# Eight separate groups of softmax sums in the last attention unit of a transformer layer

## The diff under test

In the last unit (`unit == NU`) the fourth pair gets a group and a slot of its own, by `add_pair`, and TensorE sums eight groups there. All other units stay as they are. The semaphore counts that the engines wait for follow from that.

```diff
+        def joins(unit, j):
+            return j == LONG and unit < NU
+
-        def added(kt, half):
+        def added(unit, kt, half):
             j = kt // 2
+            if unit == NU:
+                return 2 * j + half + 1
             return 2 * j + half + 1 + (2 * (kt % 2) if j == LONG else 2 if j > LONG else 0)
-        def group_of(j):
-            return j if j < LONG else j - 1
-        def slot_of(u, j):
-            return (GROUPS * u + group_of(j)) % 2
+        def group_of(unit, j):
+            return j if j < LONG or unit == NU else j - 1
+        def slot_of(unit, u, j):
+            return (GROUPS * u + group_of(unit, j)) % 2
...
-                            if j == LONG:
+                            if joins(unit, j):
                                 add_to_group(unit, u, j)
                             else:
                                 add_pair(unit, u, j)
...
-                    act.wait_ge(sums_used, GROUPS * (before + 1))
+                    act.wait_ge(sums_used, GROUPS * (before + 1) + before // NU)
...
-                                if hd % 2 == 0 and (kt % 2 == 0 or (kt - NSLOT) // 2 == LONG):
+                                if hd % 2 == 0 and (kt % 2 == 0 or joins(unit, (kt - NSLOT) // 2)):
...
-                    if j == LONG - 1:
+                    if joins(unit, j + 1):
                         return
```

More of the change, by code:

```diff
@@ L1219, in add_pair @@
                         k = 2 * j
-                        pool.wait_ge(sums_used, GROUPS * unit + group_of(j) - 1)
+                        pool.wait_ge(sums_used, GROUPS * unit + group_of(unit, j) - 1)
                         pool.wait_ge(probs_ready, GH * (KT * unit + k + 1) + 2 * hp + 2)
-                        pool.tensor_tensor(psum2[:, slot_of(u, j), heads, :], probs[:, k % NSLOT, heads, :],
+                        pool.tensor_tensor(psum2[:, slot_of(unit, u, j), heads, :], probs[:, k % NSLOT, heads, :],
                                            probs[:, (k + 1) % NSLOT, heads, :], ALU.add).then_inc(sums_ready, 1)
@@ L1230, in add_to_group @@
                             heads = slice(2 * hp, 2 * hp + 2)
-                            total = psum2[:, slot_of(u, j), heads, :]
-                            pool.wait_ge(sums_ready, ADDS * unit + added(kt, hp) - 2)
+                            total = psum2[:, slot_of(unit, u, j), heads, :]
+                            pool.wait_ge(sums_ready, ADDS * unit + added(unit, kt, hp) - 2)
                             pool.wait_ge(probs_ready, GH * (KT * unit + kt) + 2 * hp + 2)
@@ L1301, in _ @@
                                     act.wait_ge(probs_used, KT * unit + kt - NSLOT + 1)
-                                if hd % 2 == 0 and (kt % 2 == 0 or (kt - NSLOT) // 2 == LONG):
+                                if hd % 2 == 0 and (kt % 2 == 0 or joins(unit, (kt - NSLOT) // 2)):
                                     n_before, old = divmod(kt - NSLOT, KT)
-                                    act.wait_ge(sums_ready, ADDS * (unit + n_before) + added(old, hd // 2))
+                                    act.wait_ge(sums_ready, ADDS * (unit + n_before) + added(unit + n_before, old, hd // 2))
                                 act.activation(probs[:, kt % NSLOT, hd, :], st_ps[:, n % RING, :], ACT.Exp,
@@ L1521, in sums @@
                         pe.wait_ge(out_copied, 2 * unit)
-                    pe.wait_ge(sums_ready, ADDS * unit + added(2 * j + 1, 1))
+                    pe.wait_ge(sums_ready, ADDS * unit + added(unit, 2 * j + 1, 1))
                     for hd in range(GH):
-                        mm = pe.matmul(l_ps[hd * HD:(hd + 1) * HD, :], ones[:, :], psum2[:, slot_of(u, j), hd, :],
+                        mm = pe.matmul(l_ps[hd * HD:(hd + 1) * HD, :], ones[:, :], psum2[:, slot_of(unit, u, j), hd, :],
                                        start=j == 0, stop=j == PAIRS - 1)
```

## What the kernel has to compute

```python
h = _ada_norm(x, cond, ln1_g, ln1_b, ada1_w, ada1_b)
q, k, v = (_split_heads(h @ w + b) for w, b in ((wq, bq), (wk, bk), (wv, bv)))
sin, cos = _rotary_sin_cos(x.shape[1])
q, k = _apply_rotary(q, sin, cos), _apply_rotary(k, sin, cos)
scores = jnp.einsum('bhqd,bhkd->bhqk', q, k) / np.sqrt(HD)
attn = jax.nn.softmax(jnp.where(attn_mask[:, None, None, :], scores, -jnp.inf), axis=-1)
out = jnp.einsum('bhqk,bhkd->bhqd', attn, v).transpose(0, 2, 1, 3).reshape(x.shape)
x = x + out @ wo + bo
h = _ada_norm(x, cond, ln2_g, ln2_b, ada2_w, ada2_b)
return x + jax.nn.gelu(h @ ff_w1 + ff_b1, approximate=False) @ ff_w2 + ff_b2
```

## Where the time went without the edit

| | us |
|---|---|
| Time before, median of 3 runs (2712.5 to 2713.2) | 2713.19 |
| The profiled execution's own time | 2713.3 |
| Its span | 2711.3 |
| TensorE busy | 2622.2 (97%) |
| VectorE busy | 1855.2 (68%) |
| GpSimd busy | 1751.6 (65%) |
| ScalarE busy | 1633.4 (60%) |

### One profiled run, no edit

How to read it: one execution, slowest core, us unless ns; L and a number is a source line. 1 busy time by engine, 2 the same in 40 slices (tenths; PEclk the granted TensorE clock), 3 DMA queues, 4 the chain that set the end, 5 groups by cost and what they waited for, 6 DMA issues and landing times. The chain is left out here.

```text
span 2711.3 us, 63954 instructions
## 1 busy us (share of the span) xinstructions
PE 2622.2 (97%) x27040; PEld 1184.3 (44%) x27040; DVE 1855.2 (68%) x3077; ACT 1633.4 (60%) x2593; POOL 1751.6 (65%) x899
## 2 busy tenths in 40 slices
PE   5989789999999999999999999999899999999999
PEld 4444334444445444444444344343244444444444
DVE  6788688888888888888888888888632342334231
ACT  2334308888888888888888888888632133213312
POOL 1666538999989999999999999999722120211110
PEclk9999889999999999999999999999999999999999
DMA  6566420111101111111101111010012111201110
GB/s 230 183 180 193 127 90 28 43 30 36 38 28 44 38 32 34 36 36 38 36 30 38 34 37 40 26 59 12 11 55 63 49 30 47 63 16 57 53 32 16
DMA packets 150650, 153.66 MB, mean 57 GB/s; under 512 B 53550, under 2 KB 115374, under 8 KB 149334
## 3 DMA queue, kind: packets, MB, share of 16 engines
q1 hardware_dynamic: 149496, 148.71, 17.9%
q10 hardware_dynamic: 868, 0.86, 0.1%
HBM read 99.16 MB, written 42.76 MB: 52 GB/s over the span
## 5 line engine op out<-in xcount | busy, mean ns | idle before, releaser
L1306 ACT ACTIVATE probs<-st_ps,sc 128x512 f32<-128x512 f32 x2048 | 1268.8, 687 | 253.8 <-PE st_ps L1496 243.2
L1333 DVE TENSOR_REDUCE block_max<-max_ps 128x1 f32<-128x512 f32 x1984 | 1254.5, 685 | 213.6 <-PE max_ps L1426 205.9
L1223 POOL TENSOR_TENSOR psum<-probs 128x1024 f32<-128x1024 f32 x448 | 1057.4, 2388 | 132.8 <-PE l_ps L1524 129.0
L1728 PE MATMUL y_ps<-w,gh 128*128 128x512 f16 x1536 | 332.8, 379 | 0.0
L1809 ACT ACTIVATE gf<-u_ps,b,sc 128x512 f32<-128x512 f32 x128 | 99.5, 777 | 360.3 <-PE u_ps L1718 324.5
L1235 POOL TENSOR_TENSOR psum<-psum,probs 128x1024 f32<-128x1024 f32 x128 | 300.9, 2390 | 0.0
L1786 DVE SCALAR_TENSOR_TENSOR gh<-gf,sc,gh 128x512 f16<-128x512 f32 x128 | 106.6, 838 | 251.1 <-ACT gh L1828 251.1
L1511 PE MATMUL o_ps<-probs,vst 128*32 128x512 f32 x2064 | 269.5, 594 | 0.0
L1511 PE MATMUL o_ps<-probs,values_or_outputs 128*32 128x512 f32 x2048 | 269.4, 592 | 0.0
L1524 PE MATMUL l_ps<-psum,ones 128*32 128x512 f32 x1808 | 237.4, 594 | 3.2 <-POOL psum L1223 2.9
L1728 PEld LDWEIGHTS y_ps<-w,gh 128*128 128x128 f16 x1536 | 150.3, 98 | 181.2
(11 more groups left out here) (157 smaller groups left out, 2801.0 us busy)
## 6 DMA issues: line engine op xcount, KB each, us to landing
keys_or_tokens<-in_L_cond_ff_w SPq DMA_DIRECT2D x16, 1024.0 KB, 8.8
inv_sum<-inverses SPq DMA_DIRECT2D x132, 64.0 KB, 2.0
v<-vt SPq DMA_DIRECT2D x8, 1024.0 KB, 5.9
keys_or_tokens<-in_x SPq DMA_DIRECT2D x8, 1024.0 KB, 8.1
out<-keys_or_tokens SPq DMA_DIRECT2D x7, 1024.0 KB, 4.2
o_hi<-ohl SPq DMA_DIRECT2D x33, 128.0 KB, 1.9
o_lo<-ohl SPq DMA_DIRECT2D x33, 128.0 KB, 1.9
adaw<-in_L_cond_ada_w SPq DMA_DIRECT2D x2, 2048.0 KB, 12.2
```

The costliest lines, as they stand in the source:

```text
L1223: pool.tensor_tensor(psum2[:, slot_of(u, j), heads, :], probs[:, k % NSLOT, heads, :], probs[:, (k + 1) % NSLOT, heads, :], ALU.add).then_ ...
L1306: act.activation(probs[:, kt % NSLOT, hd, :], st_ps[:, n % RING, :], ACT.Exp, scale=keep["sc"][:, C_ALPHA:C_ALPHA + 1]).then_inc(probs_rea ...
L1333: dve.reduce_max(block_max[:, par, j // NQ, j % NQ:j % NQ + 1], max_ps[:, slot, :], AX.X).then_inc(max_used, 1)
L1728: mm = pe.matmul(y_ps[:, t % 2, :], gh[:, gp, m, t * P:(t + 1) * P], keep["w2"][:, wp, m, :], start=n == 0 and m == 0, stop=n == 2 and m = ...
```

## On the chip

Run time stayed within half a per cent, down by 0.18%.

The changed kernel takes 2707.74 us (median of 10 runs, 2703.22 to 2710.74), the kernel before 2713.07 us (10 runs, 2711.3 to 2715.63): the ratio is 0.9982 with a 95% interval of 0.9974 to 0.999, so 4.9 us less, between 2.7 and 7.1 (the medians themselves differ by 5.3). The forecast was 2708.6 us.

What follows compares the result with a forecast made beforehand. GpSimd was taken as the pacer of the last attention unit around its stand-still, holding VectorE's norm. 3.9 us from the earlier restart plus 0.7 us from the last wait gave 4.6 us: 2708.6 us, range 2707.0 to 2711.2.

Steps and rivals of the forecast that it cites:

- GpSimd's additions hold VectorE's small operations: Last attention unit's norm: four small operations take about 2.3 us each beside GpSimd's four additions, 0.16 us once GpSimd stands still.
- The fourth pair, now in a slot of its own, waits 0.7 us for that slot's earlier sums, and its two additions take 4.7: Last unit's fourth pair: waits about 0.7 us for the second group's sums; two additions (4.7 us) end near 1932.5, not 1936.5.
- Two of the norm's small operations are held instead of four, one or two others may cost 0.2 us outside the additions, GpSimd restarts 3.9 us earlier: VectorE's norm in the last unit: two held operations, others 0.2 us each outside; GpSimd restarts near 1936.3, 3.9 us saved.
- The last pair's wait of 1.36 us for sums partly goes, worth 0.7 us: End of last unit: TensorE's 4.26 us idle and slow matmuls after it shrink, so the 1.36 us wait partly goes: 0.7 us.
- The saving reaches the end, and the sums of the additional group fall where TensorE has slack: After the restart all follows GpSimd, the feed-forward stage only shifts; additional sums (1.03 us) fall in TensorE's slack.
- the last term: The 0.7 us counted for the last pair's wait for sums in the last unit, added to 3.9 us.

## Looking back

### Why the prediction was right, and which term was too small

The main cause: GpSimd is what the last attention unit waits for, and the change takes two of its additions (4.7 us) from the stretch ahead of the point where it stands still for VectorE's norm. Its two additions and the wait for the new slot take 5.44 us there instead of the 9.38 of four additions, so it restarts 3.90 us earlier; a later wait of 1.36 us goes too, the stage ends 5.06 us earlier in the traces, and the median falls from 2713.07 to 2707.74 us. With two additions of the same size put back on data that nobody waits for, and eight groups kept, the kernel takes 2713.06 us.

- *GpSimd's additions hold VectorE's small operations.* Right. They take 1.95 to 2.30 us each beside an addition and 0.16 or 0.17 with GpSimd still. With the stand-still moved ahead of the fourth pair in the kernel before, the norm ends 24.67 us after GpSimd's first pair of the unit instead of 32.84, the four additions follow, and the fifth pair starts 1.06 us later than before. The Trainium skill, SBUF — State Buffer, section "Who interferes with whom", says that a VectorE instruction with two SBUF inputs contends with a GpSimd instruction that reads SBUF, as does one in a two-port mode, over a pair of ports that is an exclusive lock. The trace agrees: the norm's SCALAR_TENSOR_TENSOR with two SBUF inputs (L121) took 2.29 us beside an addition, 0.16 alone. The three TENSOR_SCALAR operations that were held in the kernel before read one tensor, and no trace shows in which mode they ran.
- *The fourth pair, now in a slot of its own, waits 0.7 us for that slot's earlier sums, and its two additions take 4.7.* Right: 0.73 and 4.71 us.
- *Two of the norm's small operations are held instead of four, one or two others may cost 0.2 us outside the additions, GpSimd restarts 3.9 us earlier.* Right: two ran at 0.17 us in the gap ahead of the additions, two were held, and 3.90 us were saved. The two cost nothing behind the additions: GpSimd stands still for 3.74 us in both kernels.
- *The last pair's wait of 1.36 us for sums partly goes, worth 0.7 us.* Mis-sized. All of it went; the last four additions took 10.22 us instead of 4.70 + 5.33, so from GpSimd's restart to the end of its last operation 1.13 us were saved. Before, ScalarE had run out of free slots (it waits 4.83 us for GpSimd) and TensorE stood still for 4.26 us, and its matmuls then ran at 0.51 of full clock; now it idles 0.72 and 0.97 and stays at full clock. With two additions put back and eight groups kept, the idle (4.88), the slow matmuls (0.62 for four, not 0.40) and the wait (1.12) all came back, so they come with the additions ahead of the restart and not with the number of groups. A late restart alone does not make them: with the early stand-still in the kernel before, the fifth pair starts 1.06 us later still and the wait is gone. The traces put the wait down to the lower clock behind the long idle: the 100 matmuls from the end of that idle to the sums that the last pair waits for took 12.17 us before and 10.81 now, and the difference of 1.36 is the wait. No run kept the idle and the full clock, so this is worked out and not shown.
- *The saving reaches the end, and the sums of the additional group fall where TensorE has slack.* Right: the first matmul of the feed-forward stage comes 5.06 us earlier, 3.43 us after GpSimd's last operation (3.46 before), and the sums (1.03 us) delay no exponential: ScalarE runs 21 of them without a break in 12.34 us there.

The sum was 4.6 us; the traces give 5.06, and the runs' ratio 4.9 with an interval of 2.7 to 7.1. The runs alone are too wide to tell 4.6 from 5.06; that the last term was too small rests on the traces.

### What to carry to other kernels

Where one engine's operations hold another's, as GpSimd's additions hold VectorE's small operations here, their work hardly overlaps in either order: add up both. Moving four additions (9.4 us) behind the norm shifted GpSimd's restart by only 1.06 us, while taking two of them out (4.7 us) brought it forward by 3.90, as a new wait of 0.73 took most of the rest. Look behind such a stretch as well: a wait there may go with it when a third engine no longer idles, which gave 1.1 us more here.

### What the runs showed of the hardware

An operation of VectorE that is held counts as busy in the profile: 128x4 operations stand there with 2.29 us, with no idle time ahead of them, so the hold shows in the mean duration and in the end. In the kernel before the fourth held operation ends at 1936.51 and GpSimd's four additions at 1936.49. About one held operation gets through for each addition: four beside four additions, two beside two. The additions lose little by these small operations: the fourth pair's four took 9.38 us with the norm beside them and 9.28 with the norm ahead of them. Beside VectorE's 128x512 subtractions with two SBUF inputs, at the end of the unit, GpSimd's last two additions took 5.33 us, where two others took 4.70.

TensorE's clock also fell without a long idle. In the kernel before with the early stand-still, TensorE had several short idles at full clock, none over 1.31 us, and the next 5.8 us were granted 0.54 (the windows of that kernel; the columns are the stretch, its length, the busy time and instructions of PE, PEld, DVE, ACT and POOL, the granted clock, and the DMA's share and GB/s):

```profile
1933.50:1939.20 5.70, 2.70 (x32) 0.71 (x32) 0.00 (x0) 2.95 (x6) 5.66 (x3) 1.00 0.01 3
1939.20:1945.00 5.80, 4.72 (x32) 0.92 (x28) 0.00 (x0) 2.88 (x5) 5.80 (x3) 0.54 0.00 0
```

In the changed kernel with the same early stand-still the idles were 1.17, 0.18 and 1.30 us, TensorE was busy for 3.05 us of a stretch of the same length, and the clock stayed at full speed behind it:

```profile
1932.80:1938.50 5.70, 3.05 (x40) 0.72 (x32) 0.00 (x0) 2.94 (x6) 5.65 (x3) 1.00 0.01 3
1938.50:1944.30 5.80, 5.80 (x72) 2.01 (x68) 0.81 (x1) 5.71 (x11) 5.80 (x3) 1.00 0.00 0
```
